# Query-key products of six batches as three fp32r products, with transposed x split on GpSimd

**Profiler page.** How to read it: one execution, slowest core, us unless ns; L and a number is a source line. 1 busy time by engine, 2 the same in 40 slices (tenths; PEclk the granted TensorE clock), 3 DMA queues, 4 the chain that set the end, 5 groups by cost and what they waited for, 6 DMA issues and landing times.

```text
span 161.4 us, 3105 instructions
## 1 busy us (share of the span) xinstructions
PE 146.2 (91%) x996; PEld 129.0 (80%) x996; DVE 108.4 (67%) x332; ACT 77.6 (48%) x225; POOL 87.4 (54%) x100
## 2 busy tenths in 40 slices
PE   7978999999999978979999999999999999999500
PEld 2767888989886866868888999999999888898500
DVE  0157698988969759996587679667664545477750
ACT  3165566634388688722453454253333222224660
POOL 8129300000161069950787777777777777745980
PEclk9999999999999999999999999999999999999985
DMA  4999999600000000150112221121011111817035
GB/s 107 332 331 389 396 403 422 250 0 4 0 0 0 6 0 0 76 205 4 35 32 55 57 51 37 42 57 39 30 49 53 47 33 39 284 55 241 2 97 163
DMA packets 9327, 17.83 MB, mean 111 GB/s; under 512 B 1474, under 2 KB 4420, under 8 KB 8800
## 3 DMA queue, kind: packets, MB, share of 16 engines
q1 hardware_dynamic: 7568, 14.64, 25.8%
q0 software_dynamic: 1600, 2.79, 6.4%
q10 hardware_dynamic: 144, 0.21, 0.5%
HBM read 12.34 MB, written 5.91 MB: 113 GB/s over the span
## 4 chain that ended last, share of the span: by engine, by line
PE 80%; DVE 8%; ACT 5%; POOL 2%; issue 2%; POOLq 1%; ACTq 0%; DVEq 0%
PE bank L735 18%; PE bank L716 11%; PE bank L718 10%; PE bank L717 10%; PE bank L453 3%; PE bank L445 3%; PE bank L483 3%; PE bank L492 3%; PE bank L511 3%; PE bank L571 2%; PE bank L461 2%; PE bank L748 2%; PE bank L472 2%; POOL rs L1011 1%; ACT x2g L865 1%
## 5 line engine op out<-in xcount | busy, mean ns | idle before, releaser
L911 ACT ACTIVATE gel<-bank 128x512 f32<-128x512 f32 (+2 forms) x44 | 23.2, 531 | 32.6 <-PE bank L718 31.6
L735 PE MATMUL bank<-W,hT 128*128 128x128 f32 x292 | 36.0, 275 | 0.0
L735 PEld LDWEIGHTS bank<-W,hT 128*128 128x128 f32 x292 | 35.3, 191 | 0.8
L1277 DVE TENSOR_TENSOR hT<-bank,gel 128x512 f32<-128x512 f32 (+2 forms) x44 | 26.1, 598 | 12.7 <-PE bank L718 8.2
L992 POOL DMA_INDIRECT xe<-x_d,gidx x25 | 25.9, 1036 | 12.9 <-issue 6.4
L1003 POOL DMA_INDIRECT sum_d<-x,idx x25 | 24.6, 985 | 7.6 <-issue 7.3
L716 PE MATMUL bank<-x2Th,W1h 128*128 128x512 f32 x48 | 19.8, 413 | 1.2 <-DVE W1l L1170 0.8
L718 PE MATMUL bank<-x2Th,W1l 128*128 128x512 f32 x48 | 18.9, 394 | 0.0
L717 PE MATMUL bank<-x2Tl,W1h 128*128 128x512 f32 x48 | 18.9, 394 | 0.0
L983 POOL TENSOR_SCALAR x<-r,mv,rs 128x128 f32<-128x128 f32 x4 | 3.3, 820 | 26.2 <-DVE nmr L1151 26.2
L716 PE MATMUL bank<-xeTh,W1h 128*128 128x384 f32 (+1 forms) x40 | 13.2, 330 | 0.0
(11 more groups left out here) (206 smaller groups left out, 307.5 us busy)
## 6 DMA issues: line engine op xcount, KB each, us to landing
W<-in_w SPq DMA_DIRECT2D x1, 2048.0 KB, 14.0
sum_d<-xe SPq DMA_DIRECT2D x2, 1024.0 KB, 16.9
x_d<-x2g SPq DMA_DIRECT2D x4, 276.0 KB, 2.6
xT<-in_xt SPq DMA_DIRECT2D x4, 256.0 KB, 5.1
ctxT<-in_ctxt SPq DMA_DIRECT2D x1, 1024.0 KB, 7.2
x2g<-in_w2t SPq DMA_DIRECT2D x1, 1024.0 KB, 15.9
ctxT<-sum_d SPq DMA_DIRECT2D x2, 512.0 KB, 4.3
x<-sum_d SPq DMA_DIRECT2D x4, 256.0 KB, 3.7
```

Source lines behind the costliest of these rows:

```text
L735: last = nc.tensor.matmul(into, hT[:, u % NH, c, P * t:P * (t + 1)], W2[:, e, c, :], start=(c == 0), stop=(c == 1))
L911: nc.scalar.activation(gel[:, c, 0:P * n], pH[c][:, 0:P * n], ACT.Gelu).then_inc(h_gelu, 1)
L1277: tt(hT[:, u % NH, c, 0:P * n], pH[2 + c][:, 0:P * n], gel[:, c, 0:P * n], ALU.mult).then_inc(h_ready, 1)
```

**Timings so far.**

| What | Value |
|---|---|
| Time, median of 3 runs | 163.04 us (162.82 to 163.26) |
| Profiled execution: its own time, its span | 163.27 us, 161.4 us |
| Granted TensorE clock, mean | 0.985 |
| TensorE busy | 146.2 us (91% of the span) |
| VectorE, ScalarE, GpSimd busy | 108.4, 77.6, 87.4 us |
| Query-key products on the chain that ended last | 3% of the span |
| Transfers of transposed x, each of 256 KB | 4.3 to 7.8 us from issue to landing, median 5.1 |
| Issues of these four | 0.7, 2.6, 4.1 and 7.5 us |

**Task.**

```python
def _phi(x):
    return jax.nn.elu(x) + 1.0
q = _phi(heads(x @ Wq.T + bq))
k = _phi(heads(x @ Wk.T + bk))
v = heads(x @ Wv.T + bv)
kv = jnp.einsum('bhtd,bhtm->bhdm', k, v)
z = 1.0 / (jnp.einsum('bhtd,bhd->bht', q, k.sum(axis=2) + EPS) + EPS)
out = jnp.einsum('bhtd,bhdm,bht->bhtm', q, kv, z)
...
return out @ Wo.T + bo
```

**Change tried.** For the first two batches `project_qk` is as before. For the other six, each of the two fp32 products becomes three fp32r products into the same accumulator: high weights times high x, high weights times low x, low weights times high x. ScalarE makes the high half of the weights by a copy to fp32r, VectorE the low half by a subtraction. GpSimd splits the transposed x of two batches at a time into `x2Th` and `x2Tl`: the second and third quarter ahead of its bias additions, the fourth after the fourth of them.

```diff
+        Wqkh = sb("Wqkh", [P, 2 * D], F32R)
+        Wqkl = sb("Wqkl", [P, 2 * D], F32R)
...
@@ TensorE, project_qk
-                for a, w in ((0, W_Q), (1, W_K)):
-                    last = nc.tensor.matmul(pqk[b % 2][:, a, :], W[:, w:w + D], xT[:, S * b:S * (b + 1)], start=True, stop=True)
+                if b < 2:
+                    for a, w in ((0, W_Q), (1, W_K)):
+                        last = nc.tensor.matmul(pqk[b % 2][:, a, :], W[:, w:w + D], xT[:, S * b:S * (b + 1)], start=True, stop=True)
+                else:
+                    pe.wait_ge(Wqk_split, 1)
+                    pe.wait_ge(xT_split, b // 2)
+                    at = S * (b % 2)
+                    xh, xl = (z[:, (b // 2 + 1) % 2, at:at + S] for z in (x2Th, x2Tl))
+                    for a, w in ((0, W_Q), (1, W_K)):
+                        nc.tensor.matmul(pqk[b % 2][:, a, :], Wqkh[:, w:w + D], xh, start=True, stop=False)
+                        nc.tensor.matmul(pqk[b % 2][:, a, :], Wqkh[:, w:w + D], xl, start=False, stop=False)
+                        last = nc.tensor.matmul(pqk[b % 2][:, a, :], Wqkl[:, w:w + D], xh, start=False, stop=True)
                 last.then_inc(qk_raw, 1)
@@ ScalarE, ahead of the rounds
             act.wait_ge(ld_w, 16)
+            nc.scalar.activation(Wqkh[:, :], W[:, W_Q:W_Q + 2 * D], ACT.Copy).then_inc(Wqk_high, 1)
@@ GpSimd
+            def split_xT(q):
+
+                pool.wait_ge(ld_xT[q], 16)
+                if q == 3:
+                    pool.wait_ge(qk_raw, 4)
+                of, buf = xT[:, 512 * q:512 * (q + 1)], (q + 1) % 2
+                nc.gpsimd.tensor_copy(x2Th[:, buf, :], of).then_inc(xT_high, 1)
+                pool.wait_ge(xT_high, q)
+                nc.gpsimd.tensor_tensor(x2Tl[:, buf, :], of, x2Th[:, buf, :].bitcast(F32), ALU.subtract).then_inc(xT_split, 1)
+
+            split_xT(1)
+            split_xT(2)
             pool.wait_ge(ld_x, 16)
             pool.wait_ge(ld_vec, 16)
             for b in range(B):
                 bias_x(b)
+                if b == 3:
+                    split_xT(3)
@@ VectorE, in the rounds, after phi_qk(i)
+                if i == 0:
+                    dve.wait_ge(Wqk_high, 1)
+                    tt(Wqkl[:, :], W[:, W_Q:W_Q + 2 * D], Wqkh[:, :].bitcast(F32), ALU.subtract).then_inc(Wqk_split, 1)
```

More of the change, by code:

```diff
@@ L327, in decoder_layer @@
         mean_set = sem("mean_set")
+        Wqk_high = sem("Wqk_high")
+        Wqk_split = sem("Wqk_split")
+        xT_high = sem("xT_high")
+        xT_split = sem("xT_split")
         W2_raw = sem("W2_raw")
```

**Outcome.** About level: a run takes 0.43% more time than it did.

The changed kernel takes 164.11 us in the median of 20 runs (162.41 to 165.07), the kernel before 163.0 us in 20 runs beside it (162.77 to 164.03). The ratio is 1.0043, 95% interval 1.0024 to 1.0062: slower by 0.43%, about 0.7 us. The ratio compares means and leaves out three runs of the changed kernel, of 165.0 us and more, that fell in a slower state of the chip. The other 17 do not lie around one value: eleven are between 163.96 and 164.33 us, six between 162.41 and 163.78. The profiled execution is one of the six, with 163.47 us and a span of 161.5 us; TensorE is busy for 145.6 us, VectorE for 110.3, ScalarE for 78.0 and GpSimd for 93.1, which is 5.7 us more than before.

A forecast was written before the change was run, and what follows sets the result against it. TensorE looked like the bound where the change acts, but the steady circle through VectorE's phi held no query-key product. Sum: 163.04 - 0.16 (third batch) + 0.1 (GpSimd slowing VectorE), about 163.0 us, range 162.4 to 163.8.

The forecast's parts named there:

- the shorter products lie beside the path: TensorE's query-key products: outside the steady circle of about 3.4 us, so no gain counted from the fifth batch on.
- only the third batch would gain: Third batch's query-key products at 11.12 us: no wait for phi or folded weights behind them, about 0.16 us gained.
- six passes: TensorE's fp32r passes per batch: about 0.12 us each for 256 columns, 0.70 us together, against a piece of 0.86 us.
- The fourth batch gained nothing: Fourth batch's query-key products: they end ahead of a wait for the folded weights, so no gain.
- the halves of the weights fall into idle time: ScalarE's and VectorE's making of the weight halves: done in idle time, no cost counted.
- the price of GpSimd's longer work: GpSimd beside VectorE: its longer work may slow one VectorE operation in the circle, 0.1 us.
- The split itself: GpSimd's split of 512 columns: a copy of 0.5 to 1.6 us and a subtraction of about 1.6 us.
- The way to a slower time that was named: Second quarter's split too late, third batch waits 0.5 to 1 us: about 163.7 us; slower by over 0.3% given 0.25.

**Why the prediction was wrong.**

The forecast was 163.0 us and no change, with slower given 0.25; measured were 164.11 us and a loss of 0.43%, interval 0.24 to 0.62%.

The main cause of the loss is that VectorE's phi, which joins the exp and the relu of the products and stands on the path of the first batches, has to wait for GpSimd's longer run of operations that read SBUF, the splits themselves and the bias additions that they push back. With the whole change and only GpSimd's bias additions moved, each behind a phi, and the last split with them, the kernel took 163.12 us, 0.9983 of the kernel before (interval 0.9962 to 1.0004), where the change as it is takes 1.0043 (1.0024 to 1.0062): 0.6% came back, and the third and fourth phi fell from 1.04 and 1.12 us to 0.68. With the last four batches still in fp32r, but no split beside the first phi and each bias addition started behind a phi, the kernel took 162.45 us, 0.47% below the kernel before; the change as it is stands 0.9%, 1.5 us, above that. With the splits made and nothing reading them, the profiled execution took 164.01 us, and from the first phi to the eighth went 25.78 us instead of 24.22; the runs of that kernel, all but one, spread over 162.42 to 164.35 us, and their mean, 1.0007 of the kernel before (0.9979 to 1.0035), decides nothing. The products themselves cost nothing: without splits they ran in 162.51 us.

- That the shorter products lie beside the path was right. The circle of steady rounds (masks and phi on VectorE, then the turning of k, two projections and keys times values on TensorE) lasted 3.40 us with fp32 and with fp32r. The chain of waits of the kernel before, which goes back from the work that ended last through what released each piece, counted the query-key products as a piece of 0.86 us in five rounds. What showed that they were not the limit was phi's end at 23.86 and the turning of k at 23.92, right behind it.
- That only the third batch would gain, by 0.16 us, came out: with the products alone, no splits, the stretch from its keys-times-values to attending fell from 2.15 to 1.99 us. But the working behind the size was off, and the agreement is in part luck: six passes were put at 0.70 us and took 0.81, since the first of them kept TensorE 0.22 us and not 0.12, so the passes saved 0.06 us; the other 0.1 us came from an earlier start. The fourth batch gained nothing, as forecast: from the third phi to the fourth went 5.00 us, the 4.67 of the kernel before and the third phi's delay of 0.34. In the changed kernel's profiled execution it gained nothing, since the low half of the weights stood behind a split and took 1.50 us.
- That the halves of the weights fall into idle time was wrong for VectorE's half in that execution, for this reason, and right otherwise: on its own, with GpSimd quiet, the low half took 0.42 us.
- The step that failed is the price of GpSimd's longer work, put at 0.1 us for one VectorE operation, with no row given for it. The kernel before shows one phi of 0.92 us beside a bias addition, 0.24 us too long, at a place where it cost nothing: with the additions moved away from it, the way from the first phi to the eighth stayed at 24.21 us, where it was 24.22. What the runs showed in its place: the delay is a little less than what is left of GpSimd's operation when phi begins, and each phi on the path that comes second pays it. In the changed kernel the third phi lost 0.36 us where 0.48 was left, the fourth 0.44 where 0.57 was left; with the splits made and nothing reading them, the first lost 0.86 where 1.0 was left, as the split began 0.26 us ahead of it. The Trainium skill (SBUF — State Buffer, section "Who interferes with whom") says that a VectorE instruction with two SBUF inputs contends with a GpSimd instruction that reads SBUF, that the lock on the ports they share is exclusive, and that the order of issue decides which of the two blocks. The trace agrees: phi began at 8.34 inside a subtraction that ended at 9.34, and ended at 9.88, 0.54 us after it; with the order turned round, phi 0.01 us ahead, the subtraction took 1.82 instead of 1.27 us and ended 1.14 us behind phi. In both cases the second one took 0.13 to 0.14 us less behind the first than it takes alone.
- Not all of this comes from added work. The third phi met bias additions also with GpSimd's program as it was: it took 1.07 us with the halves of the weights alone and 1.02 with the products alone, and in the kernel before it escaped by 0.02 us. New with the change are the operations beside the first and the fourth phi.
- The split itself was put at a copy of 0.5 to 1.6 us and a subtraction of about 1.6; they took 0.61 and 1.27 us with nothing in their way.
- The way to a slower time that was named, a split of the second quarter too late for the third batch, did not come about: that split was done at 10.51 us, 0.5 us ahead of the first pass.
- One term was missing on the other side: two waits of VectorE without a visible releaser, 0.13 us in the attention and 0.36 us at the end, disappeared with one more VectorE instruction in the program. From the eighth phi to VectorE's last operation go 123.9 us in the traces of the two kernels without that instruction and 123.6 in the six with it. With the halves of the weights alone the kernel took 0.9984 of the time before (interval 0.9968 to 1.0001), so the timed runs alone do not show the gain; by the traces the loss would have been about 0.3 us larger without it at the end, and 0.13 in the attention.

In the changed kernel's own profiled execution the terms close: 0.36 + 0.44 at two phis, 0.04 at the third batch, less 0.13 in the attention, make the 0.7 us by which the way from the first phi to the eighth grew. But the whole execution took only 0.2 us more than that of the kernel before, 163.47 against 163.27: the 0.33 us saved behind the eighth phi, and a first phi that began 0.19 us earlier (8.68 against 8.87), stand against it.

That earlier start is a third term; the prediction had none for it. The first phi begins anywhere from 8.13 to 8.87 us in the eight traces, in step with the end of the eleven multiplications of a constant with which TensorE starts: at 4.92 and 4.96 us where phi begins at 8.13, at 5.85 where it begins at 8.87, and at 5.61 to 5.84 in the others. Why they take 3.94 to 4.87 us is open; the granted clock is 1.00 there, the upper level, in all eight. This also closes the gap for the products alone, whose profiled execution was 0.7 us below that of the kernel before: 0.40 at the start, 0.33 behind the eighth phi, and a way of 24.26 us in between, where it was 24.22.

This execution of the changed kernel had the first phi ahead of the split. It is a guess from the traces, not shown, that the eleven runs near 164.1 us are those where the split came first; only one run of each kernel has a trace. A rival stands beside it: the kernel before with its bias additions moved behind the phis has no split, and its runs still form two groups, 162.37 to 162.67 and 163.09 to 163.53 us. A start of the first phi that differs from run to run would do that, and may be part of the two groups of the changed kernel.

**What to carry to other kernels.**

Before work is given to an idle GpSimd, list which VectorE operations on the path read two tensors of SBUF, and count for each the whole length of the GpSimd operation that may stand in front of it, not a small share. Which of the two waits was a matter of hundredths of a microsecond here, so a trace without a collision does not say that the next execution has none. GpSimd's free time is only free between those operations: a wait that starts each one just behind a critical VectorE operation took 0.6% off the time of the changed kernel, about 1 us. In the kernel before, where no delayed phi held up the path in the trace, the same waits changed nothing (0.9989, interval 0.9968 to 1.0010). And a piece in the chain of waits is a bound only until another engine's chain ends within a tenth of a microsecond of it; look for a circle through the engines that does not contain the piece before crediting a saving in every round.

**What the runs showed of the hardware that was not expected.**

- The order of starts decides a collision: 0.01 us ahead, phi took 0.69 us and GpSimd's subtraction 1.82; 0.26 us behind, phi took 1.54 and the subtraction 1.26. VectorE's bias of v, with one input in PSUM, took 0.45 us beside a bias addition and 0.45 us without one.
- Six fp32r passes of 256 columns take TensorE 0.81 us from the first to the next operation (10.63 to 11.44), not six times 0.12: the first pass, which follows fp32 work, starts 0.22 us ahead of the second (10.63 and 10.85 us). The four fp32 passes that they replace took 0.87 us (11.12 to 11.99), so the change saves TensorE itself 0.06 us a batch; the other 0.1 us that the third batch gained lies in the start of its first pass, 0.50 us behind keys times values where it was 0.59.
- VectorE lost 0.40 us without a visible releaser at one instruction near the end of its program in the kernel before, and 0.04 us there with one more instruction early in the program.
